# A quarter of the expert lookups computed densely on TensorE, two sequences per loop body

## What was changed

Of the four tiles of a pair of sequences, three (slots 0 to 2) go on as before, with rings of 8 rows, and the first tile of the even sequence is computed over the whole tables, half of them (`RANGE` = 64 values of an expert's first number) beside each sequence:

- SyncE streams both tables from HBM in pieces of 512 KB (`pieces`), 32 per sequence.
- TensorE multiplies every expert's `w_down` row with the 128 tokens (`dense_down`), ScalarE applies gelu (`dense_acts`).
- For 64 pairs of tokens VectorE makes one-hots of the second and the first expert number (`hot`), in 8 batches; ScalarE turns them into float32 and multiplies those of the second with the gate (`spread`); TensorE multiplies the two, which leaves for each token a matrix of gates in PSUM (`dense_gates`); VectorE multiplies the activations by it (`gate`).
- TensorE multiplies the result with `w_up` (`dense_up`).

The sums of a gathered tile now go into one accumulator of 128 columns (`mix`, one row per matmul), and the loop body holds two sequences. Several buffers share memory, and scores use four PSUM banks in turn. The tower's arithmetic stays as it is.

```diff
-GROUP = 16
-GROUPS = TILES * ROWS // GROUP
+STEP = 8
+SLOTS = 3
+STEPS = SLOTS * ROWS // STEP
+PER_ITER = STEPS // 2
+LEFT = 4
+AHEAD = 3
 RING = 4
+RANGE = EXPERTS // 2
+PIECE = 8
+PIECES = RANGE // PIECE
+STREAM = 4
+BATCH = 8
+BATCHES = P // 2 // BATCH
...
 # SyncE
+            def pieces(k, p, source, which):
+                first = 0 if source is downT else PIECES
+                for n in which:
+                    m, c = first + n, PIECE * P * (PIECES * p + n)
+                    sp.wait_ge(stream_free.sem, stream_free.at(2 * k + p, m + 1))
+                    sp.dma_start(stream[:, m % STREAM, :, :].rearrange("p c e -> p (c e)"), source[:, c:c + PIECE * P]).then_inc(
+                        stream_here[m % STREAM].sem, 16)
...
 # TensorE
+            def mix(k, n):
+                pe.wait_ge(scaled.sem, scaled.at(k, n + 1))
+                part = n % (STEPS // SLOTS)
+                for s in range(STEP):
+                    mm = pe.matmul(ps_mix[:, slot_of(n), :], ident, ring[:, n % RING, s, 1, :],
+                                   start=(part == 0 and s == 0), stop=(part == STEPS // SLOTS - 1 and s == STEP - 1))
                 mm.then_inc(slots_free.sem, 1)
...
+            def dense_down(k, p, which, first=False):
...
+                for n in which:
...
+                    w = piece(k, p, n)
+                    for bank in range(2):
+                        if n > 0:
+                            pe.wait_ge(acts_ready.sem, acts_ready.at(it, 2 * n + bank - 1))
+                        for c in range(4):
+                            mm = pe.matmul(ps_dense[bank][:, c * P:(c + 1) * P], w[:, 4 * bank + c, :], zT[:, :], start=True, stop=True)
+                        mm.then_inc(sums_in_psum.sem, 1)
...
+            def dense_gates(k, p, b):
+                it = 2 * k + p
+                if b == 0:
+                    pe.wait_ge(acts_ready.sem, acts_ready.at(it, 2 * PIECES))
+                else:
+                    pe.wait_ge(gated.sem, gated.at(it, b))
+                pe.wait_ge(spread_ready.sem, spread_ready.at(it, b + 1))
+                for q in range(BATCH):
+                    for half in range(2):
+                        rows = slice(64 * half, 64 * half + 64)
+                        mm = pe.matmul(ps_dense[half][:, RANGE * q:RANGE * (q + 1)], gate_second[rows, b % 2, q, :], one_first[rows, b % 2, q, :],
+                                       start=True, stop=True)
+                mm.then_inc(gates_in_psum.sem, 1)
+            def dense_up(k, p, which):
...
+                    w = piece(k, p, PIECES + n)
+                    for c in range(PIECE):
+                        mm = pe.matmul(ps_dense[0][:, 0:P], acts[:, PIECE * n + c, :], w[:, c, :],
+                                       start=(n == 0 and c == 0), stop=(n == PIECES - 1 and c == PIECE - 1))
+                    mm.then_inc(stream_free.sem, 1)
...
 # ScalarE
+            def dense_acts(k, p, which):
+                it = 2 * k + p
+                for n in which:
+                    act.wait_ge(sums_in_psum.sem, sums_in_psum.at(it, n + 1))
+                    act.activation(acts[:, 4 * n:4 * n + 4, :].rearrange("p r n -> p (r n)"), ps_dense[n % 2][:, :],
+                                   ACT.Gelu_apprx_tanh).then_inc(acts_ready.sem, 1)
+            def spread(k, p, b):
...
+                act.activation(one_first[:, b % 2, :, :].rearrange("p q r -> p (q r)"), hot_first[:, :, :].rearrange("p q r -> p (q r)"), ACT.Copy)
+                for q in range(BATCH):
+                    ins = act.activation(gate_second[:, b % 2, q, :], hot_second[:, q, :], ACT.Copy,
+                                         scale=pick_gate[:, BATCH * b + q:BATCH * b + q + 1])
+                ins.then_inc(spread_ready.sem, 1)
...
 # VectorE
+            def hot(k, p, b):
...
+                dve.tensor_tensor(hot_second[:, :, :], numbered[:, :].unsqueeze(1).to_broadcast([P, BATCH, P]),
+                                  pick_i[:, 1, q].unsqueeze(2).to_broadcast([P, BATCH, P]), ALU.is_equal)
+                dve.tensor_tensor(hot_first[:, :, :], numbered[:, RANGE * p:RANGE * (p + 1)].unsqueeze(1).to_broadcast([P, BATCH, RANGE]),
+                                  pick_i[:, 0, q].unsqueeze(2).to_broadcast([P, BATCH, RANGE]), ALU.is_equal).then_inc(hot_ready.sem, 1)
+            def gate(k, p, b):
...
+                dve.wait_ge(gates_in_psum.sem, gates_in_psum.at(it, b + 1))
+                for half in range(2):
+                    n = 64 * half + BATCH * b
+                    ins = dve.tensor_tensor(acts[:, :, n:n + BATCH], acts[:, :, n:n + BATCH],
+                                            ps_dense[half][:, :].rearrange("p (q r) -> p r q", q=BATCH), ALU.mult)
+                ins.then_inc(gated.sem, 1)
...
 # TensorE's order for one sequence, every "if" left out
+            def head(k, p, ...):
+                dense_down(k, p, range(PIECES // 2, PIECES))
+                mixed(1); mixed(2)
+                chunks(it + 1)
+                dense_gates(k, p, 0)
+                attend(it + 1, range(0, 2)); mixed(3); attend(it + 1, range(2, 4))
+                dense_gates(k, p, 1)
+                attend(it + 1, range(4, 6))
+                dense_gates(k, p, 2)
+                attend(it + 1, range(6, HEADS))
+                dense_gates(k, p, 3)
+                mixed(4)
+                attention_out(it + 1); second_ffn(it + 1)
+                dense_gates(k, p, 4)
+                mixed(5)
+                linear_attention(it + 1)
+                dense_gates(k, p, 5)
+                linear_attention_out(it + 1)
+                mixed(6)
+                dense_gates(k, p, 6)
+                turn(it + 1, 4, z); halves(it + 1, range(0, 4))
+                dense_gates(k, p, 7)
+                halves(it + 1, range(4, HEADS))
+                mixed(7)
+                dense_up(k, p, range(0, PIECES // 2))
+            def tail(k, p, ...):
+                token_mix(it + 2)
+                dense_up(k, p, range(PIECES // 2, PIECES))
+                turn(it + 2, 1, xhat); mixed(8)
+                queries_keys(it + 2); mixed(9); mixed(10)
+                scores(it + 2); mixed(11)
+                dense_down(*after, range(0, PIECES // 2))
+                turn_sort_keys(it + 2)
+                mix(*step_at(*after, 0))
...
 # every engine
-            with pe.Fori(0, batches - 2) as i:
-                head(i)
-                tail(i)
+            with pe.Fori(1, pairs - 1) as i:
+                head(i, 0)
+                tail(i, 0)
+                head(i, 1)
+                tail(i, 1)
```

More of the change, by code:

```diff
@@ L352, in _ @@
-            store(batches - 1)
-            for t in range(TILES):
-                sp.wait_ge(stored[t].sem, 16 * batches + 1)
+            for n in range(SLOTS + 1):
+                sp.sem_inc(stored[n].sem, 1)
+            sp.sem_inc(stream_free.sem, STREAM)
+            def pieces(k, p, source, which):
[5 more added lines that the diff above has]
+                        stream_here[m % STREAM].sem, 16)
@@ new lines, in store, with turn @@
+            def store(k, n):
+                row = ((k * 2 + (0, 1, 1, 0)[n]) * TILES + (1, 0, 1, 0)[n]) * P
+                sp.wait_ge(out_ready[n].sem, out_ready[n].at(k, 1))
+                sp.dma_start(out[bass.ds(row, P), :], out_rows[:, n, :]).then_inc(stored[n].sem, 16)
+            early, late = range(0, STREAM), range(STREAM, PIECES)
+            def turn(k, p, left=True, coming=True):
+                pieces(k, p, up, early)
+                if p == 0 and left:
+                    store(k - 1, 2)
+                if p == 1:
+                    store(k, 1)
+                pieces(k, p, up, late)
+                if coming:
+                    pieces(*next_to(k, p), downT, early)
+                if p == 1:
+                    store(k, 3)
+                if coming:
+                    pieces(*next_to(k, p), downT, late)
+                if p == 0:
+                    store(k, 0)
@@ L356, in _ @@
+            pieces(0, 0, downT, range(PIECES))
+            turn(0, 0, left=False)
+            turn(0, 1)
+            with sp.Fori(1, pairs - 1) as i:
+                turn(i, 0)
+                turn(i, 1)
+            turn(pairs - 1, 0)
+            turn(pairs - 1, 1, coming=False)
+            store(pairs - 1, 2)
+            for n in range(SLOTS + 1):
+                sp.wait_ge(stored[n].sem, 16 * pairs + 1)
         @block.gpsimd
@@ L388, in _ @@
             gather_embeddings(0)
             gather_embeddings(1)
[L390 to L395, removed]
+            with pool.Fori(0, pairs - 1) as i:
+                gather_experts(i, range(0, 2))
+                gather_embeddings(i * 2 + 2)
+                gather_experts(i, range(2, 14))
+                gather_embeddings(i * 2 + 3)
+                gather_experts(i, range(14, STEPS))
@@ L397, in _ @@
+            gather_experts(pairs - 1, range(STEPS))
         @block.tensor
@@ new lines, in turn_picks, with piece @@
```

(144 more changed lines are left out.)

706 lines of the change are left out of this document (409 added, 297 removed).

## The computation

```python
qh = (q_tok @ Wq.T + bq).reshape(-1, H, 2, HALF)             # H = K = 8, E = 128
sub_scores = jnp.einsum('nhcf,hcef->nhce', qh, keys)
s, idx = jax.lax.top_k(sub_scores, K)
all_scores = (s[:, :, 0, :, None] + s[:, :, 1, None, :]).reshape(-1, H, K * K)
all_idx = (idx[:, :, 0, :, None] * E + idx[:, :, 1, None, :]).reshape(-1, H, K * K)
best_s, best_pos = jax.lax.top_k(all_scores, K)
indices = jnp.take_along_axis(all_idx, best_pos, axis=-1)    # 64 of 16384 per token
w_down, w_up = w_down_embed[indices], w_up_embed[indices]
x = jax.nn.gelu(jnp.einsum('nd,nhkd->nhk', q_tok, w_down))
vals = x * jax.nn.softmax(best_s, axis=-1)
out = jnp.einsum('nhk,nhkd->nd', vals, w_up)
```

## Baseline

| of the profiled execution | |
|---|---|
| its span (the median of the timed runs is 10928.97) | 10942.2 us |
| TensorE matmul busy | 6671.8 us, 61% |
| VectorE busy | 8329.3 us, 76% |
| ScalarE busy | 3855.3 us, 35% |
| GpSimd busy | 8067.1 us, 74% |
| granted TensorE clock, mean | 0.745 |
| DMA, mean over the span | 100 GB/s |

### Its profile

How to read it: one execution, slowest core, us unless ns; L and a number is a source line. 1 busy time by engine, 2 the same in 40 slices (tenths; PEclk the granted TensorE clock), 3 DMA queues, 4 the chain that set the end, 5 groups by cost and what they waited for, 6 DMA issues and landing times.

```text
span 10942.2 us, 119040 instructions
## 1 busy us (share of the span) xinstructions
PE 6671.8 (61%) x20046; PEld 3859.1 (35%) x20046; DVE 8329.3 (76%) x41188; ACT 3855.3 (35%) x10954; POOL 8067.1 (74%) x8329
## 2 busy tenths in 40 slices
PE   4566666665666666666666666666666666666663
PEld 3333333333333333333333333333333333333331
DVE  6777787787777777877877778778777777787784
ACT  1333333333333333333333333333333333333332
POOL 2777777777777777777777777777777777777777
PEclk7777777777777777777777777777777777777776
DMA  1333333333333333333333333333333333333333
GB/s 39 102 103 102 103 101 102 103 101 102 102 102 102 102 102 103 101 102 103 102 102 103 102 103 101 102 103 101 102 102 102 102 102 102 103 102 102 102 102 98
DMA packets 419437, 1098.56 MB, mean 100 GB/s; under 512 B 136161, under 2 KB 154210, under 8 KB 418914
## 3 DMA queue, kind: packets, MB, share of 16 engines
q0 software_dynamic: 397888, 1084.76, 34.7%
q1 hardware_dynamic: 21026, 9.45, 0.3%
HBM read 1085.28 MB, written 8.39 MB: 100 GB/s over the span
## 4 chain that ended last, share of the span: by engine, by line
POOL 46%; DVE 22%; issue 18%; PE 9%; DMA 2%; DVEq 2%; ACT 1%; POOLq 0%; SPq 0%; ACTq 0%; PEldq 0%
POOL ring L383 45%; DVE half_i L1069 5%; DVE half_s L1064 3%; PE ps_mix L596 3%; DVE ring L1140 2%; DMA ring<-table,x_index 2%; DVE best_p L1095 1%; DVE expert L1108 1%; POOL emb_rows L370 1%; PE ps_wide L477 1%; DVE masked_v L1104 1%; DVEq L833 1%; PE ps_wide L444 1%; DVE best_s L1089 1%; PE ps_pair L571 1%
## 5 line engine op out<-in xcount | busy, mean ns | idle before, releaser
L383 POOL DMA_INDIRECT ring<-table,x_index x8192 | 7939.0, 969 | 2722.0 <-issue 2462.5
L596 PE MATMUL ps_mix<-ring,cst 128*128 128x512 f32 x4096 | 2425.4, 751 | 801.4 <-ACT ring L751 801.4
L1140 DVE SCALAR_TENSOR_TENSOR ring<-ring,x_expert 128x128 f32<-128x128 f32 x8192 | 1838.2, 287 | 1149.0 <-DMA ring<-table,x_index 1144.3
L751 ACT ACTIVATE ring<-ring,value 128x128 f32<-128x128 f32 x8192 | 2452.7, 388 | 559.2 <-DVE value L1147 559.2
L596 PEld LDWEIGHTS ps_mix<-ring,cst 128*128 128x128 f32 x4096 | 983.9, 249 | 2039.2 <-issue 1151.6
L438 PE MATMUL ps_tr<-cst,xhat 128*128 128x128 f32 x512 | 155.3, 400 | 1430.8 <-DVE xhat L905 1430.8
L518 PE MATMUL ps_wide<-masked_v,weights 128*128 128x272 f32 x4096 | 1006.3, 400 | 27.6 <-DVE picked L1012 23.6
L518 PEld LDWEIGHTS ps_wide<-masked_v,weights 128*128 128x128 f32 x4096 | 760.8, 191 | 288.3 <-DVE picked L1012 117.9
L1140 DVE DVE_READ_ACCUMULATOR ring<-ring,x_expert 128x1 f32 x8192 | 668.2, 82 | 0.0
L438 PEld LDWEIGHTS ps_tr<-cst,xhat 128*128 128x128 f32 x512 | 70.7, 186 | 1560.8 <-DVE xhat L905 1537.2
L1016 DVE TENSOR_REDUCE hashed<-picked 128x136 f32<-128x544 f32 x512 | 548.1, 1071 | 46.7
(11 more groups left out here) (208 smaller groups left out, 10719.8 us busy)
## 6 DMA issues: line engine op xcount, KB each, us to landing
ring<-table,x_index POOLq DMA_INDIRECT x8192, 2.9
out<-out_rows SPq DMA_DIRECT2D x128, 64.0 KB
emb_rows<-emb,ids_now POOLq DMA_INDIRECT x128, 3.4
w_sb<-w POOLq DMA_DIRECT2D x2, 512.0 KB, 6.2
ring<-wq POOLq DMA_DIRECT2D x1, 512.0 KB, 8.3
ring<-keysT POOLq DMA_DIRECT2D x1, 512.0 KB, 9.0
ring<-wblk SPq DMA_DIRECT2D x1, 256.0 KB
cst<-consts SPq DMA_DIRECT2D x1, 174.5 KB
```

Source lines behind the costliest of these rows:

```text
L383: pool.indirect_dma_start(out=ring[:, g % RING, s, :, :].rearrange("p a d -> p (a d)"), out_offset=None, in_=table, in_offset=bass.Indirec ...
L596: mm = pe.matmul(ps_mix[:, :, :], ident, ring[:, g % RING, 4 * n:4 * n + 4, 1, :], start=(first and n == 0), stop=(g % (GROUPS // TILES) = ...
L751: ins = act.activation(ring[:, g % RING, s, 1, :], ring[:, g % RING, s, 1, :], ACT.Copy, scale=value[:, g % RING, s:s + 1])
L1140: ins = dve.scalar_tensor_tensor(row, row, 1.0, x_expert[:, t, :], ALU.mult, ALU.mult, accum_out=dot[:, g % 2, s:s + 1])
```

## Expected

VectorE was to set the end instead of GpSimd: 142 us busy, 22.9 us idle and about 2 us of new waits make 167 us a sequence, times 64: 10690 us, range 10200 to 11550.

## Timing with the edit

The edit cost 13.9% of the run time.

The changed kernel takes 12441.54 us (12433.8 to 12457.72) against 10930.67 us, a ratio of 1.1385 with a 95% interval of 1.1369 to 1.1401: 13.9% slower, where 2% faster was forecast. The profiled execution took 12445.5 us.

The account below looks back on a forecast made before the run.

Parts of the forecast that it names:

- The relief: GpSimd's gathers: with 96 gathers a sequence it needs 125 us, out of 171.0 us, and no longer sets the end.
- VectorE's work: VectorE's busy time, 130.1 us a sequence before: less 9.8 us of dots, plus one-hots and gate products, 138 to 145 us.
- the idle time: VectorE's idle time for other things than gathers: 22.9 us a sequence, added unchanged to its busy time.
- 2 us of new waits: VectorE's waits that the change brings: about 2 us a sequence, added to busy and idle time.
- The path: Which engine sets the end: VectorE instead of GpSimd, at 167 us a sequence, with TensorE coming close.
- The one-hots: VectorE's 8 batches of 1024 and 512 elements: 0.99 to 1.84 us a batch, 7.9 to 14.7 us added.
- TensorE's work: TensorE's busy time a sequence: 104.2 us less 37.9, plus dense and gate matmuls, 140 to 156 us.
- The rival that was named: TensorE's in-order queue keeps 25 us of waits beside 156 us of work: 181 us a sequence, about 11600 us; slower 0.39.

## Looking back

### Why the prediction was wrong

**The main cause.** In the steps below the kernel lost as much by its new arrangement (the rewritten order of the queues, with groups and ring of half the size) as by the dense tile. On the way from 10931 to 12442 us, each run taking up where the last one ends:

| what the kernel does | us | step |
|---|---|---|
| old loop, all expert rows gathered | 10931 | |
| old loop, three quarters of the rows | 9701 | -1230 |
| new loop, the same three quarters, no dense tile | 11020 | +1319 |
| new loop with the dense tile | 12442 | +1422 |

The relief is real and worth 1230 us: with a quarter of the expert rows (their gathers, dots, scaling and sums) left out of the old loop, the ratio to before was 0.8874 (0.8860 to 0.8889). The new loop gives that back before any dense work is done. The steps are those of this sequence of kernels; in another sequence they could divide differently.

**Where the arrangement loses 1319 us.** A ring of 64 instead of 32 gathered rows took 248 us off. Moving the sums of five groups and the scaling of two behind the tower's next step in TensorE's and ScalarE's queues, with all the work kept, took 623 us more off (11020, 10771, 10148 us). In the new loop a group's scaling (2.4 us) and sums (3.8 us) stood, for example, between the transposes of the normalised tokens and the query, key and value matmul, where the kernel before had nothing (from the one to the other 8.0 us, before 1.1); VectorE waited 385.9 us in all for that matmul, and 19.5 us once the sums came behind it. The tower passes from VectorE to TensorE to ScalarE and back, so expert work that stands ahead of its next step in an in-order queue makes VectorE wait for it. The last 447 us, down to the old loop's 9701, stay open: the groups of 8 instead of 16 rows, the sums of one row instead of four per matmul, the two-sequence body, the shared buffers and the scores in other banks were not tried one by one. Nor was the better order tried with the dense tile in place.

**Where the dense tile loses 1422 us.** VectorE is busy 23.4 us longer a sequence with it (122.6 to 146.0), 1499 us in all. That the time grew by about as much does not make VectorE's work the cause: with its one-hots and gate products cut to an eighth of their elements it was busy 17.9 us less a sequence (1146 us in all), and the kernel took only 237 us less. With three quarters of TensorE's dense matmuls left out the kernel took 388 us less, at a lower granted clock (0.833 to 0.737). The whole dense tile, with ScalarE's part and the streams, is worth 1422 us, more than twice these two together, so much of what one engine does for it is hidden behind another. What a cut of these two alone, made together, would give was not tried.

**The step that failed: the idle time.** The forecast summed VectorE's work, 138 to 145 us a sequence, the 22.9 us that it idled before for other things than gathers, and 2 us of new waits, 167 us in all, where a sequence took 194.5. Busy time came to 146.0, just above the forecast, and the waits for gathered rows fell from 17.9 to 2.2 us, nearly as forecast. The other idle time came to 46.2 us instead of 25: that is 21 of the 27 us by which a sequence was underestimated. It was carried over as if it belonged to VectorE, but it hangs on the order and the buffers, which the change rewrote: without the dense tile it was already 42.0 us (43.5 with a ring of 64 rows, and 33.8 once the sums were moved), in the old loop with the same rows 27.5. The path was wrong with it: VectorE was to set the end, and in the changed kernel TensorE holds 42% of the chain that ended last, VectorE 27%. The halved ring had no term in the sum at all. An estimate: with the 27.5 us of the old loop in place of 46.2 a sequence would take 175.7 us and the kernel 11245 us, still more than before: even with the old loop's idle time the dense tile would have cost more than the relief gave.

**The one-hots** (VectorE marking the expert numbers) were put between two rates, 0.99 and 1.84 us a batch; they took 1.90 us (1220 and 683 ns), at the slow one. The comparison of 1280 bf16 elements in the old kernel, which took 823 ns, repeats an operand only along an outer axis. The Trainium skill (VectorE: DVE Perf Modes, "What auto-detection actually checks") says that the faster mode for 16-bit data wants every tensor in steps of one element; the trace agrees, as 1024 bf16 elements with an operand repeated along the inner axis took 1220 ns, and a product of 1024 bf16 elements without repetition took 692 ns in the old kernel.

**TensorE's work** was forecast at 140 to 156 us a sequence and came to 144.4. The rival that was named, TensorE with 156 us of work keeping 25 us of waits, pointed to the right side and to the right engine's queue, but had the work too large and the waits too small: 144.4 us and 50.1. The amount of work was not what counted most, as with 24.9 us of busy time taken away the sequence shortened by 6.2 us only, at a lower granted clock (0.737 for 0.833).

**What a single repair does.** With the sort keys' transposes put ahead of the four dense pieces in front of them, VectorE's 522 us of waiting for them went and the kernel took 12466 us, the same: the wait for gathered rows rose from 144 to 572 us, while GpSimd waited 4116.5 us for slots of the ring that has half its former size. A wait named in the profile was worth what the next one behind it left. With the second half of the dense up-projection moved back, the kernel took 12279 us, 1.3% less.

### What to carry to other kernels

When the pacing engine of a hand-interleaved loop is relieved, the next floor can be the chain of short steps that passes from engine to engine, as here, where no engine was busier than 75%; find the floor by leaving the relieved work out of the old loop (9701 us here) before a new loop is built. In in-order queues put bulk work behind the step that another engine waits for, into the time in which the queue waits itself: that took 10771 us to 10148 where several steps were moved together, and, with the dense tile in place, nothing or 1.3% where one step was moved alone. And when an order is rewritten or a buffer shrinks, the idle time of the old loop is no term of the new sum.

### What the runs showed of the hardware

Where the granted clock was 1.00 (2.4 GHz), a float32 gate matmul with 64 rows and 64 columns, its weights new each time, took 0.125 us (32 records, 16 matmuls, in 2.00 us), half of the 0.256 us of one with 128 rows and 128 columns (16 records, 8 matmuls, in 2.05 us). Over the whole execution, at a mean clock of 0.833, the 8192 gate matmuls took 1159.1 us, 0.141 us each.

With three quarters of the dense matmuls gone the mean granted clock fell from 0.833 to 0.737, and TensorE's busy time fell by 24.9 us a sequence where about 36 had been worked out from the rows: the matmuls that stay ran slower. The sums of the gathered rows, the same 12288 records, took 1921.8 us in the changed kernel and 2207.6 us in this one:

```profile
L680 PE MATMUL ps_mix<-ring,cst 128*128 128x128 f32 x12288 | 2207.6, 355 | 823.1 <-ACT ring L953 802.7
```
